# Own rows of two graph-attention layers added inside the walks over the edges

**Profile.** One profiled execution on the slowest core, in us unless ns is written; L12 is line 12 of the kernel. 1 busy time (PEld: TensorE's weight loads), 2 busy tenths in 40 slices (PEclk: granted clock), 3 DMA queues, 4 the chain that ended last, 5 costly groups with the idle time before them and its releaser, 6 DMA issues. The chain is left out here.

```text
span 3193.9 us, 71779 instructions
## 1 busy us (share of the span) xinstructions
PE 2643.7 (83%) x16531; PEld 2044.6 (64%) x16532; DVE 2412.3 (76%) x7804; ACT 1260.7 (39%) x4575; POOL 1937.0 (61%) x1978
## 2 busy tenths in 40 slices
PE   6789889889888988486888887877778775999997
PEld 5677777767777777365666665655556554567675
DVE  5698888889888888896766766678878776446455
ACT  3455555555555554133333231444444224121211
POOL 0267777777777776873777777777777735011111
PEclk9899999999999999788999998989999865999999
DMA  6467777777777776433446636333333347232320
GB/s 185 142 192 208 209 210 210 209 209 211 209 208 211 208 209 189 114 104 102 133 131 214 230 106 186 107 106 105 107 106 106 106 113 256 88 115 73 120 73 9
DMA packets 217448, 489.31 MB, mean 153 GB/s; under 512 B 47565, under 2 KB 97241, under 8 KB 217258
## 3 DMA queue, kind: packets, MB, share of 16 engines
q0 software_dynamic: 119696, 367.15, 41.0%
q1 hardware_dynamic: 82782, 106.04, 10.5%
q10 hardware_dynamic: 14780, 13.93, 1.4%
HBM read 427.70 MB, written 64.16 MB: 154 GB/s over the span
## 5 line engine op out<-in xcount | busy, mean ns | idle before, releaser
L769 POOL DMA_INDIRECT w_G<-table,w_idx x880 | 853.3, 970 | 347.6 <-issue 255.3
L1231 POOL DMA_INDIRECT weights<-table,w_idx x880 | 840.2, 955 | 313.2 <-issue 250.7
L886 PE MATMUL PS<-w_G,w_S 128*128 128x260 f32 x3520 | 889.2, 396 | 121.6 <-DVE ACC L978 102.8
L886 PEld LDWEIGHTS PS<-w_G,w_S 128*128 128x128 f32 x3520 | 639.9, 192 | 227.6 <-issue 95.1
L1438 PE MATMUL PS<-weights 128*128 128x257 f32 x1760 | 534.7, 437 | 134.1 <-DVE ACC L1635 67.1
L1438 PEld LDWEIGHTS PS<-weights 128*128 128x128 f32 x1760 | 341.0, 214 | 243.2 <-issue 148.5
L966 DVE TENSOR_TENSOR w_G<-w_G 128x512 f32<-128x512 f32 x660 | 436.9, 690 | 23.6 <-ACT w_G L799 7.7
L810 ACT ACTIVATE w_G<-w_G 128x64 f32<-128x64 f32 x1760 | 441.3, 335 | 0.0
L978 DVE TENSOR_TENSOR ACC<-ACC,PS 128x520 f32 x464 | 319.8, 689 | 19.9 <-PE PS L886 19.9
L1259 ACT ACTIVATE w_PW<-w_Z 128x4 f32<-128x4 f32 x220 | 45.2, 205 | 692.2 <-DVE w_Z L1620 692.2
L2398 POOL DMA_INDIRECT out<-Oe,who x64 | 62.9, 983 | 414.5 <-DVEq L2450 411.3
(11 more groups left out here) (335 smaller groups left out, 3837.4 us busy)
## 6 DMA issues: line engine op xcount, KB each, us to landing
xbuf<-XR SPq DMA_DIRECT2D x8, 2064.0 KB
weights<-in_L_ffn_w SPq DMA_DIRECT2D x16, 1024.0 KB, 9.5
XB<-xbuf SPq DMA_DIRECT2D x7, 2064.0 KB, 8.3
w_G<-table,w_idx POOLq DMA_INDIRECT x880
weights<-table,w_idx POOLq DMA_INDIRECT x880
table<-row SPq DMA_DIRECT2D x49, 260.0 KB, 2.0
HR<-table SPq DMA_DIRECT2D x49, 260.0 KB, 2.8
table<-row ACTq DMA_DIRECT2D x49, 129.0 KB, 2.4
```

The source lines that it names most:

```text
L769: pool.indirect_dma_start(G[:, r, b, :], None, table, IndexOn(ap=idx[:, r, b:b + 1], axis=0)).then_inc(fetched[r], 16)
L886: last = pe.matmul(PS[:, 2 * j + a, 0:W // layer.banks], lhsT, rhs, start=b == slots[0], stop=b == slots[-1])
L1231: pool.indirect_dma_start(G[:, r, b, :], None, table, IndexOn(ap=idx[:, r, b:b + 1], axis=0)).then_inc(fetched[r], 16)
```

**Timings so far.**

| | before |
|---|---|
| time, median of 3 (us) | 3195.34 (3194.35 to 3195.8) |
| profiled execution, own time / span (us) | 3195.58 / 3193.9 |
| PE, DVE, ACT, POOL busy (us) | 2643.7, 2412.3, 1260.7, 1937.0 |
| HBM read, written (MB) | 427.70, 64.16 |

**Reference program.**

```python
def _gat_conv(x, edge_index, W, att_src, att_dst, bias, heads, out_ch, concat):
    loops = jnp.arange(n)
    src = jnp.concatenate([edge_index[0], loops])
    dst = jnp.concatenate([edge_index[1], loops])
    h = (x @ W).reshape(n, heads, out_ch)
    a_src = jnp.sum(h * att_src[None], axis=-1)
    a_dst = jnp.sum(h * att_dst[None], axis=-1)
    e = jax.nn.leaky_relu(a_src[src] + a_dst[dst], NEG_SLOPE)
    m = jax.ops.segment_max(e, dst, num_segments=n)
    p = jnp.exp(e - m[dst])
    denom = jax.ops.segment_sum(p, dst, num_segments=n)
    alpha = p / denom[dst]
    out = jax.ops.segment_sum(h[src] * alpha[..., None], dst, num_segments=n)
...
h = jax.nn.elu(_gat_conv(h, edge_index, W1, att_src1, att_dst1, b1, H1, C1, True))
return _gat_conv(h, edge_index, W2, att_src2, att_dst2, b2, 1, D, False)
```

**Change tried.** In `walk`, SyncE loads each tile's own rows into a ring of two (`HS`), ScalarE scales them by `SELF` in eight activations and copies `SELF` into the columns of the denominators, and VectorE adds the result to `ACC` two batches later: one tile in every third batch of the first three of four blocks, the last tile in the fourth. `HS` lies over two tiles that only a branch for wide logits uses. In `walk2` VectorE multiplies and adds the own rows within the stage "keys", one tile a batch. `between` and `deliver` then load no rows and add none: the quotient is taken of `ACC` in place, and GpSimd has one memset left in `between`.

```diff
@@ -724,8 +724,12 @@
         XG = place("x" + tag + "Gx", [P, layer.row])
         xidx = sb("x" + tag + "idx", [P, 1], I32)
         XS = place("x" + tag + "Sx", [P, P])
-        off = place("x" + tag + "off", [P, P])
-        diag = place("x" + tag + "diag", [P, H, P])
+        wide_path = sb("x" + tag + "wide_path", [P, P + H * P])
+        off = wide_path[:, 0:P]
+        diag = wide_path[:, P:].rearrange("p (h q) -> p h q", h=H)
+        HS = wide_path[:, 0:2 * ROW1].rearrange("p (u n) -> p u n", u=2)
+        mine_in = [sem(f"{tag}mine_in{u}") for u in range(2)]
+        self_ready, mine_scaled, mine_added = sem(tag + "self_ready"), sem(tag + "mine_scaled"), sem(tag + "mine_added")
         mxs = sb("x" + tag + "mxs", [P, H])
         xreleased = sem("x" + tag + "x_released")
         xstaged, xfetched, xused = sem("x" + tag + "x_staged"), sem("x" + tag + "x_fetched"), sem("x" + tag + "x_used")
...
@@ -738,8 +742,20 @@
 
         block = st.enter_context(nc.Block())
 
+        def mine_at(b, late):
+
+            c, u = divmod(b.base - late, BLOCK)
+            if b.fixed:
+                return At(None, 2, TILES - 1) if (c, u) == (KT - 1, 0) and not late or late and b.base == NB - 5 else None
+            return At(b.loop, 2, 16 * c + (u - 1) // 3) if c < KT - 1 and u in (1, 4) else None
+
         @block.sync
         def _(sp):
+            sp.wait_ge(xz_ready, 1)
+            for t in range(TILES):
+                if t > 1:
+                    sp.wait_ge(mine_added, t - 1)
+                sp.dma_start(HS[:, t % 2, :], table[t * P:(t + 1) * P, :]).then_inc(mine_in[t % 2], 16)
             if H == 1:
                 sp.wait_ge(blank_ready, 2)
                 for e in range(EXPERTS):
...
@@ -810,6 +826,18 @@
                         last = act.activation(feat, feat, ACT.Copy, scale=G[:, r, B - 1, w:w + 1])
                     last.then_inc(act_scaled, 1)
 
+            def scale_mine(t):
+                u = t.slot(2)
+                if t.fixed or t.base == 0:
+                    act.wait_ge(self_ready, 1)
+                act.wait_ge(mine_in[u], t.round(2) * 16 + 16)
+                mine = SELF[:, bass.ds(t.n, 1), :].rearrange("p t h -> p (t h)")
+                for h in range(H):
+                    at = h // 4 * HALF + h % 4 * C1
+                    act.activation(HS[:, u, at:at + C1], HS[:, u, at:at + C1], ACT.Copy, scale=mine[:, h:h + 1])
+                act.activation(HS[:, u, :].rearrange("p (a c) -> p a c", a=2)[:, :, 4 * C1:], mine.rearrange("p (a h) -> p a h", a=2),
+                               ACT.Copy).then_inc(mine_scaled, 1)
+
             for n in range(RING):
                 stage(n, n)
             for at in range(HALFWAY, TILES, 4):
...
@@ -835,10 +863,14 @@
                 weigh(n + 2, (r + 2) % RING)
                 copy_turned(n + 3, (r + 3) % RING)
 
-            for n, r, q in turns(act, 0, NB - RING, RING):
-                act.wait_ge(fetched[r], filled(q))
+            for b in places(act, 0, NB - RING, RING):
+                n, r = b.n, b.slot(RING)
+                act.wait_ge(fetched[r], filled(b.round(RING)))
                 stage(n + RING, r)
                 step(n, r)
+                t = mine_at(b, 0)
+                if t is not None:
+                    scale_mine(t)
             for n in range(NB - RING, NB - 3):
                 step(n, n % RING)
             scale_last(NB - 2, (NB - 2) % RING)
...
@@ -982,6 +1014,11 @@
 
 
 
+            def add_mine(t):
+                dve.wait_ge(mine_scaled, t.n + 1)
+                acc = ACC[:, bass.ds(t.n, 1), :].rearrange("p t c -> p (t c)")
+                dve.tensor_tensor(acc, acc, HS[:, t.slot(2), :], ALU.add).then_inc(mine_added, 1)
+
             def step(b, hots=True, more=True):
                 n, r, q = b.n, b.slot(RING), b.round(RING)
                 scale(n + 1, (r + 1) % RING, 0)
@@ -990,9 +1027,15 @@
                 scale(n + 1, (r + 1) % RING, 1)
                 for k, j, _ in steps_of(b)[:-1]:
                     merge(k, j)
+                t = mine_at(b, 2)
+                if t is not None:
+                    dve.wait_ge(merged, steps_of(b)[-2][0] + 2)
+                    add_mine(t)
                 if more:
                     logits(n + 2, (r + 2) % RING, q + (r + 2) // RING,
                            (lambda b: one_hot(n + 4, (r + 4) % RING, (b,))) if hots else lambda b: None)
+                if t is not None:
+                    dve.wait_ge(mine_added, t.n + 1)
 
             bound_ = Chain(dve, bound_own)
             by_head = AD[:, :, 0:H].rearrange("p t h -> p h t")
...
@@ -1204,11 +1250,20 @@
             sp.dma_start(WO[:, :], dev["w_out"]).then_inc(mix_in, 16)
             for tile, v in ((bo, "b_out"), (go, "g_out"), (bb2, "b2")):
                 sp.dma_start(tile[:, :], dev[v].partition_broadcast(P)).then_inc(mix_in, 16)
+            def mine(t):
+                if t > 1:
+                    sp.wait_ge(mine_added, t - 1)
+                sp.dma_start(HS[:, t % 2, :], table[t * P:(t + 1) * P, :]).then_inc(mine_in[t % 2], 16)
+
             for t in range(TILES):
                 if t >= 6:
                     sp.wait_ge(a_y, t - 5)
                 rows = P if t < TILES - 1 else LAST
                 sp.dma_start(XA[0:rows, t % 6, :], x[t * P:t * P + rows, :]).then_inc(xa_in[t % 6], 16)
+                if t >= 4:
+                    mine(t - 4)
+            for t in range(TILES - 4, TILES):
+                mine(t)
             sp.wait_ge(blank_ready, 2)
             for e in range(EXPERTS):
                 rows = xbuf[e * CT * P:(e + 1) * CT * P, :].rearrange("(p j) n -> p j n", p=P)
...
@@ -1666,7 +1721,19 @@
                         dve.memset(mask[h * MD:(h + 1) * MD, h * MD:(h + 1) * MD], 1.0)
                     mix_.link(dve.tensor_reduce(kmx[:, TILES:TILES + 1], KE[:, N:N + MEM], X, ALU.max))
 
-            def keys(a):
+            def add_mine(t, b):
+                if t.among(TILES):
+                    dve.wait_ge(merged, steps_of(b)[-2][0] + 2)
+                    if t.fixed and t.base == 0:
+                        dve.wait_ge(self_ready, 1)
+                    dve.wait_ge(mine_in[t.slot(2)], t.round(2) * 16 + 16)
+                    acc = ACC[:, bass.ds(t.n, 1), :].rearrange("p t c -> p (t c)")
+                    dve.scalar_tensor_tensor(acc, HS[:, t.slot(2), 1:ROW2], SELF[:, bass.ds(t.n, 1), :].rearrange("p t a -> p (t a)"), acc,
+                                             ALU.mult, ALU.add).then_inc(mine_added, 1)
+                    dve.wait_ge(mine_added, t.n + 1)
+
+            def keys(a, b):
+                add_mine(a.back(2), b)
                 t = a.back(5)
                 if t.among(TILES):
                     rows = LAST if t.fixed and t.base == TILES - 1 else P
@@ -1803,7 +1870,7 @@
                 if mixing == "prepare":
                     prepare(a.base)
                 elif mixing == "keys":
-                    keys(a)
+                    keys(a, b)
                 elif mixing == "fold":
                     fold(a.base)
                 elif mixing == "queries":
...
@@ -1842,50 +1905,21 @@
         def members(g):
             return range(4 * g, min(4 * g + 4, TILES))
 
-        def by_head(a):
-            return a.rearrange("p (a h c) -> p a h c", a=2, h=4)
-
-        def others(t):
+        def by_head(t):
             return ACC[:, t, :].rearrange("p (a c) -> p a c", a=2)[:, :, 0:4 * C1].rearrange("p a (h c) -> p a h c", h=4)
 
-        def on_vector(t):
-            return t % 4 == 3
+        def columns(t, k):
+            at = k // 2 * HALF + k % 2 * P
+            return ACC[:, t, at:at + P]
 
         @block.sync
         def _(sp):
-            def fetch(t):
-                sp.dma_start(HR[:, t % 4, :], table1[t * P:(t + 1) * P, :]).then_inc(mine_in[t % 4], 16)
-
-            for t in range(4):
-                fetch(t)
-            for t in range(4, TILES):
-                sp.wait_ge(mine_scaled, t - 3)
-                fetch(t)
             for u in range(4):
                 sp.wait_ge(stored[u], 16 * len(range(u, TILES, 4)))
 
         @block.gpsimd
         def _(pool):
-            def scale_mine(t):
-                pool.wait_ge(mine_in[t % 4], 16 * (t // 4) + 16)
-                if t >= RING:
-                    pool.wait_ge(turned, FT * ((t - RING) // 4 + 1))
-                pool.tensor_tensor(by_head(HP[:, t % RING, :]),
-                                   HR[:, t % 4, :].rearrange("p (a c) -> p a c", a=2)[:, :, 0:4 * C1].rearrange("p a (h c) -> p a h c", h=4),
-                                   one(SELF[:, t, :].rearrange("p (a h) -> p a h", a=2), 3, C1), ALU.mult).then_inc(mine_scaled, 1)
-
-            def add_others(t):
-                if not on_vector(t):
-                    pool.wait_ge(mine_scaled, t + 1)
-                    o4 = by_head(HP[:, t % RING, :])
-                    pool.tensor_tensor(o4, o4, others(t), ALU.add).then_inc(mine_added, 1)
-
```

(81 more changed lines are left out.)

**Effect.** Change in run time: -1.1%.

The changed kernel takes 3158.4 us (median; 3157.8 to 3162.0), the one before 3194.85 us beside it: a ratio of 0.9888 (95% interval 0.9871 to 0.9906), 36.5 us less.

| stage | before (us) | after (us) | change |
|---|---|---|---|
| walk of layer one | 1149.3 | 1164.4 | +15.1 |
| between the walks | 188.5 | 136.1 | -52.4 |
| walk of layer two | 1121.2 | 1124.7 | +3.5 |
| `deliver`, to the first expert's transposes | 122.0 | 118.4 | -3.6 |
| experts | 474.3 | 474.3 | 0.0 |

What follows compares the result with a forecast made beforehand. GpSimd's gathers were taken to bound the walks, and VectorE, then TensorE after the change, the stage between. Sum: 3195 + 5 (walks) - 35 - 7 (between them) - 12 (after walk two) = 3146 us, range 3115 to 3172.

Steps and rivals of the forecast that it cites:

- The stage between the walks: Between the walks, GpSimd's work and contention with VectorE go, TensorE becomes the bound: 35 us off, plus 7.4 us of waits.
- The walks: In both walks, the added VectorE and ScalarE work fits their slack beside GpSimd's gathers: 5 us charged for both together.
- The stage after walk two: After walk two, 23.2 us of additions and 6.9 us of waits go, partly hidden by TensorE's logits: 12 us off.
- The way to slower: In walk one, ScalarE's burst of about 2.5 us stretches every tile's batch: 122 us more, about 3264 us; slower overall 0.07.

**Why the prediction was right, and which terms of it were off.**

The prediction was 3146 us, faster by 49 us, with 3115 to 3172 us as its range; measured were 3158.4 us, faster by 36.5 us. The direction and the main cause were right. The kernel is faster because GpSimd no longer works between the walks while VectorE does: that stage fell from 188.5 to 136.1 us, and with GpSimd's products and sums put back on tiles that nobody reads it went back to 177.4 us and the kernel to 1.001 of the time before: the longer walks use up the 11 us that the stage still gained.

That the sum missed by only 12 us is in part luck. The walks grew by 18.6 us where 5 were charged, and the stage after walk two gave 3.6 us where 12 were taken off: 22 us too hopeful. The stage between the walks gave 10 us more than was taken off and covered nearly half of that.

**The stage between the walks: right, a little small.** The forecast took 42 us off; 52.4 went. The two slowed operations fell as it had sized them: 49 quotients from 1115 to 683 ns, 21 us, and 52 last steps of the ELU's curve from 1134 to 657 ns, 25 us. It then let TensorE, 43 of 60 us busy before, become the bound, and TensorE was: 57.1 of 60 us. TensorE's own work shrank too, which the forecast had not counted: the granted clock rose from 0.83 to 0.93 over the stage, and TensorE's busy time fell from 126.9 to 115.8 us. With GpSimd's work put back both returned, to 0.84 and 126.7 us. The other surplus is at the start: TensorE's first transposes came 16.1 us into the stage before and come 3.4 us into it now, 12.7 us where 7.4 were counted.

**The walks: the term that failed.** The forecast charged 5 us for both, since VectorE and ScalarE had slack in a batch and the gathers run batches ahead. That slack was there: GpSimd's pause between two gathers of walk one is 0.3 us in both kernels, with one exception. But the walk goes at the pace of GpSimd's gathers, and the step took the length of a gather as given. It is not: in walk one the mean went from 970 to 990 ns, 17.7 us over 880 gathers, and the walk grew by 15.1 us (by 3.5 us in layer two). The main cause is that the new addition reads two operands from SBUF while a gather starts. 47 of 49 do, and such a gather takes 1.193 us in place of 0.945: 11.6 us. With the addition narrowed to eight columns, and all loads and activations kept, the gathers lost 11.2 of those 17.7 us. With an equally long VectorE addition at nearly the same place whose second operand lay in PSUM, 42 gathers started under it and took 948 ns, none over 950, as long as those in the same trace that nothing held. The other 6.5 us remained with the narrow addition. The traces place them under VectorE's scaling products, which read two operands from SBUF as well: the gathers held by one cost 19 us before, 26 us after the change and 26 us with the narrow addition. What moved these products against the gathers, ScalarE's new activations or the row loads, was not settled.

The Trainium skill, on the page "SBUF — State Buffer", section "Who interferes with whom", says that a VectorE instruction with two SBUF inputs contends with a GpSimd instruction that reads SBUF, and that one with at most one SBUF input, outside its two-port modes, does not. Both halves agree with this case's traces: a gather under an addition takes 1.193 us with both operands in SBUF and 0.948 us with one in PSUM, and between the walks VectorE's quotient takes 1060 ns beside GpSimd's products and 683 ns without them. The page also infers that VectorE's `tensor_tensor` does not stall the making of descriptors on GpSimd. These gathers are held by it all the same; whether it is their reading of indices or the making of descriptors that waits, no run here shows.

**The stage after walk two: too large.** The forecast took 12 us off for 23.2 us of additions and 6.9 us of waits for rows; 3.6 went. VectorE did not set this stage's pace even before: the logits come from TensorE (granted clock 0.51) in four parts, and VectorE took them up 31.0, 25.5 and 15.5 us apart before and 30.1, 25.6 and 15.5 us apart after, with a quarter less of its own work in between. The groups of VectorE's instruction that takes up the logits, in the kernel before:

```profile
L2160 DVE TENSOR_TENSOR DST<-PS,DST 128x104 f32<-128x104 f32 (+3 forms) x4 | 1.0, 260 | 5.6 <-PE PS L2248 5.6
```

and in the changed kernel:

```profile
L2159 DVE TENSOR_TENSOR DST<-PS,DST 128x104 f32<-128x104 f32 (+3 forms) x4 | 1.0, 260 | 30.5 <-PE PS L2247 30.5
```

VectorE is done sooner and waits for TensorE 30.5 us in place of 5.6: 24.9 us of what was saved turned into waiting. About half of the 3.6 us is an earlier start: TensorE's first transposes come 4.1 us into the stage in place of 5.9, and the first part's logits are taken up at 20.2 us in place of 21.9. TensorE's first product there waits for a bias to land, 4.4 us now and 6.2 before, when loads of own rows stood ahead of that load.

**The way to slower** that the forecast named, ScalarE's burst stretching each tile's batch by 2.5 us to 3264 us, did not come. (Its 122 us stand in place of the 5 us charged for the walks.) GpSimd's waits for ScalarE's indices are 74.7 us after and 75.6 before, 72.2 us of them ahead of the first gather in both.

**What to carry to other kernels.**

Where an engine that issues gathers sets the pace, price an addition to another engine's idle time also by what it does to one gather: here 0.25 us each, though no semaphore tied the two. Look in the order of time for the other engine's operations that run across a gather's start, count their operands in SBUF, and compare the gathers that start under them with the rest. Work moved off an engine that slows its neighbour is worth more than its own busy time says, but only up to the next bound, and behind an engine that already paces a stage it is worth next to nothing.

**What was not expected of the hardware.**

A gather of GpSimd's is held by VectorE only at its start. One that starts under a VectorE addition of two SBUF operands ends 0.82 us after that addition, with little spread (0.814 to 0.822 us; the gathers are 0.977 to 1.230 us long). One that had started before is not lengthened: in the changed kernel 64 gathers under which a scaling product or an own-row addition begins within 0.13 us take 0.946 us on average, none over 0.952. In layer two's walk, where the added operation takes 486 ns, the mean gather went only from 955 to 958 ns.

Two operands in SBUF are not the only way to hold a gather. In the changed kernel two gathers that start under casts of one SBUF operand (784 wide, to bf16) take 1.262 and 1.303 us, and in layer two 69 that start under one-hot comparisons of one SBUF tensor with a column take over 0.960 us, none over 1.059.
